# The narrow attentions of an eight-layer model, rebuilt around bf16 leading parts and two-head steps

**Trace summary.** One profiled execution on the slowest core, in us unless ns is written; L12 is line 12 of the kernel. 1 busy time (PEld: TensorE's weight loads), 2 busy tenths in 40 slices (PEclk: granted clock), 3 DMA queues, 4 the chain that ended last, 5 costly groups with the idle time before them and its releaser, 6 DMA issues.

```text
span 413.8 us, 6191 instructions; the slowest of 8 cores (405.5 to 413.8 us)
## 1 busy us (share of the span) xinstructions
PE 350.7 (85%) x2291; PEld 215.4 (52%) x2308; DVE 234.5 (57%) x569; ACT 196.1 (47%) x373; POOL 93.1 (23%) x93
## 2 busy tenths in 40 slices
PE   2738999879778997899987999999749987899885
PEld 0413554326323333789954666666548952455463
DVE  6788731683588514565447455654481136985244
ACT  1346774482258953543344344344244424666432
POOL 8950000020200008900030364554270000000000
PEclk9978999999979998999998699999988997999999
DMA  8699910007880051000094000000400000000000
GB/s 127 176 263 282 344 59 2 0 13 167 217 255 0 2 120 33 3 1 2 0 274 133 0 2 0 2 1 2 155 30 2 2 0 0 2 0 2 2 0 14
DMA packets 8642, 27.78 MB, mean 67 GB/s; under 512 B 1594, under 2 KB 3811, under 8 KB 7940
## 3 DMA queue, kind: packets, MB, share of 16 engines
q1 hardware_dynamic: 8034, 26.01, 22.6%
q10 hardware_dynamic: 578, 1.37, 1.4%
HBM read 25.92 MB, written 1.44 MB: 66 GB/s over the span
## 4 chain that ended last, share of the span: by engine, by line
PE 51%; issue 18%; DVE 17%; ACT 7%; DMA 4%; POOL 1%; SPq 0%; POOLq 0%; DVEq 0%; ACTq 0%
PE ps L732 10%; PE ps L1114 7%; PE ps L747 6%; PE ps L1146 4%; DVE mx L549 3%; PE ps L416 3%; PE ps L469 3%; DMA rows<-in_rows 2%; PE ps L447 2%; DVE xn L161 2%; PE ps L1092 2%; ACT pbuf L520 2%; DVE junk L546 1%; PE ps L446 1%; DMA ks<-k_slots 1%
## 5 line engine op out<-in xcount | busy, mean ns | idle before, releaser
L732 PE MATMUL ps<-xnT,weights_a 128*128 128x256 f32 x192 | 48.1, 403 | 8.0 <-ACT pbuf L770 5.3
L520 ACT ACTIVATE pbuf<-ps 128x512 f32<-128x512 f32 x80 | 44.3, 595 | 17.4 <-PE ps L447 16.5
L167 POOL TENSOR_TENSOR norm_st<-norm_st,half 128x2 f32<-128x2 f32 x8 | 5.6, 696 | 196.4 <-DVE norm_st L150 196.4
L416 PE MATMUL ps<-ks,qs 128*128 128x512 bf16 x85 | 32.9, 424 | 14.9 <-issue 6.7
L732 PEld LDWEIGHTS ps<-xnT,weights_a 128*128 128x128 f32 x192 | 37.5, 202 | 13.8 <-issue 7.3
L447 PE MATMUL ps<-qs,ks 128*128 128x256 bf16 x192 | 38.0, 273 | 0.6 <-ACT pbuf L520 0.5
L1192 ACT ACTIVATE pbuf<-ps 128x512 f32<-128x512 f32 x32 | 19.1, 597 | 38.0 <-PE ps L1114 38.0
L1114 PE MATMUL ps<-weights_b,ks 128*128 128x256 f32 (+1 forms) x128 | 33.0, 404 | 0.0
L1229 DVE TENSOR_REDUCE mx<-ps 128x1 f32<-128x512 f32 x32 | 20.6, 685 | 17.1 <-PE ps L1092 10.3
L469 PE MATMUL ps<-pbuf,vs 128*9 128x256 f32 x384 | 28.7, 381 | 0.0
L1114 PEld LDWEIGHTS ps<-weights_b,ks 128*128 128x128 f32 (+1 forms) x128 | 25.6, 203 | 5.8 <-issue 0.7
(11 more groups left out here) (257 smaller groups left out, 645.8 us busy)
## 6 DMA issues: line engine op xcount, KB each, us to landing
weights_a<-in_ffn_w SPq DMA_DIRECT2D x8, 512.0 KB, 12.8
weights_a<-in_ffn_w SPq DMA_DIRECT2D x2, 2048.0 KB, 13.6
ks<-k_slots SPq DMA_DIRECT2D x9, 384.0 KB, 7.1
wide<-in_wide_w SPq DMA_DIRECT2D x1, 2048.0 KB, 25.4
weights_b<-in_ffn_w SPq DMA_DIRECT2D x4, 512.0 KB, 26.9
weights_a<-in_ffn_w1a SPq DMA_DIRECT2D x4, 512.0 KB, 9.3
weights_a<-in_ffn_w1b SPq DMA_DIRECT2D x4, 512.0 KB, 10.5
k_slots<-kparts SPq DMA_DIRECT2D x9, 128.0 KB, 3.4
```

Source lines behind the costliest of these rows:

```text
L416: pe.matmul(A[q][:, :], c.qs[:, j, q * P:q * P + P], c.ks[:, j, :], start=True, stop=True).then_inc(s["s1"].sem, 1)
L520: act.activation(c.pT[g % 2][:, h % GROUP, 2 * hf:2 * hf + 2, :], scores, ACT.Exp).then_inc(s["exped"].sem, 1)
L732: ins = pe.matmul(c.ps[i % 4][:, g * S:g * S + S], w[:, e, f * P:f * P + P], c.xnT[:, :], start=True, stop=True)
```

**Starting point.**

| what | value |
|---|---|
| time, median of 3 (lowest, highest) | 416.21 us (416.06, 417.08) |
| span of the profiled execution, slowest core | 413.8 us |
| busy: PE, DVE, ACT, POOL | 85%, 57%, 47%, 23% |
| chain that ended last | PE 51%, issue 18%, DVE 17%, ACT 7%, DMA 4% |
| row maxima L546 and L549, 32 a layer | 0.69 us each; one starts 0.61 us after another |
| exponentials L520, 80 in one group | 0.60 us each; two take 1.09 us |
| exponentials of attention 0 | 39.36 to 66.9 us |
| exponentials of attention 1 | 125.22 to 149.2 us |
| exponentials of attention 3 | 354.33 to 388.4 us |

**Computes.**

```python
x = x + _L0_xattn_ref(_layernorm(x), ctx, ctx, mask_Bx1xSxS2, Wq, bq, ...)   # narrow, masked
x = x + _L0_ffn_ref(_layernorm(x), ...)
x = x + _L1_xattn_ref(_layernorm(x), ctx, ctx, mask_BxS2, ...)              # narrow, key mask
x = x + _L1_ffn_ref(_layernorm(x), ...)
x = x + _L2_xattn_ref(...); x = x + _L2_ffn_ref(...)                        # wide attention
x = x + _L3_xattn_ref(_layernorm(x), ctx, fside_1x1xSxS2, ...)              # narrow, biased
x = x + _L3_ffn_ref(...)
# each narrow attention, per head:
scores = q @ k.T / sqrt(8) (+ mask or bias)
attn = softmax(scores); out = concat(attn @ v) @ Wo
```

**Modification.** Row maxima are taken from the product of the leading bf16 parts alone, in matmuls over 32 partition rows, two heads on different rows, straight from `qparts` and `kparts`: they need neither the query slots nor the key slots. The heads are handled two a step. GpSimd splits the maxima in two bf16 parts, TensorE writes them transposed into rows 96 and 97 of the bank that holds the slots of those two heads, and one ScalarE copy moves slots and shift together. The rows that pick the shift are constant -1 rows of `ks`. The weights are put in head order on the chip. The second scores follow one step behind the maxima (three in attention 0), and the work that gets keys of the next layer ready on VectorE stands behind the maxima. The mask of attention 1 is also added in the maxima. The diff, cut:

```diff
-SHIFT_ROW = 96
-SHIFT_ROWS = 3 * GROUP
-MASK_ROW = SHIFT_ROW + SHIFT_ROWS
+SHIFT_ROW = PARTS * PART_ROWS
+SHIFT_PARTS = 2
+MASK_ROW = SHIFT_ROW + SHIFT_PARTS
...
+def head_at(n):
+    return GROUP * (n % GROUP) + n // GROUP
...
     def load(self, sp, heads, signal):
         c = self.core
+        to, of = (w.rearrange("r (g i) t -> r g i t", i=GROUP) for w in (c.ks[:, :, :], c.kd))
         for block in range(PARTS):
-            sp.dma_start(c.ks[block * PART_ROWS:block * PART_ROWS + PART_ROWS, heads, :], c.kd[:, heads, :]).then_inc(signal.sem, 16)
+            sp.dma_start(to[block * PART_ROWS:block * PART_ROWS + PART_ROWS, :, heads, :], of[:, :, heads, :]).then_inc(signal.sem, 16)
...
+    def head_rows(self, eng, i):
+        c, s = self.core, self.s
+        eng.wait_ge(*s["q_p0"].at(1))
+        return eng.tensor_scalar(c.qz[:, i, :], c.qparts[:, 0, :], c.own[:, i:i + 1], None, ALU.mult)
...
+    def shifts(self, pe, b):
+        c, s = self.core, self.s
+        pe.wait_ge(*s["m_ready"].at(b + 1))
+        for k in range(2):
+            for q in range(QC):
+                at = k * S + q * P
+                ins = pe.matmul(c.ps[7][SHIFT_ROW:SHIFT_ROW + SHIFT_PARTS, at:at + P], c.mparts[:, q, 2 * b + k, :], c.identb[:, :],
+                                start=True, stop=True, skip_group_check=True)
+        ins.then_inc(s["m_tr"].sem, 1)
+    def gpsimd(self, pool):
+        c, s = self.core, self.s
+        for b in range(HP):
+            pool.wait_ge(*s["maxed"].at(4 * b + 4))
+            m, parts = c.mx[:, :, 2 * b:2 * b + 2], c.mparts[:, :, 2 * b:2 * b + 2, :]
+            high = parts[:, :, :, 0:1].rearrange("p q n o -> p q (n o)")
+            pool.tensor_copy(high, m).then_inc(s["m_high"].sem, 1)
+            pool.wait_ge(*s["m_high"].at(b + 1))
+            pool.tensor_tensor(parts[:, :, :, 1:2].rearrange("p q n o -> p q (n o)"), m, high, ALU.subtract).then_inc(s["m_ready"].sem, 1)
+    def leading(self, pe, u):
+        c, s = self.core, self.s
+        b, q = divmod(u, QC)
+        wait(pe, s["maxed"], 2 * u - 2)
+        for k in range(2):
+            j, i = (2 * b + k) % GROUP, (2 * b + k) // GROUP
+            if q == 0 and k == 0:
+                pe.wait_ge(*s["qz"].at(i + 1))
+            r = slice(PART_ROWS * j, PART_ROWS * j + PART_ROWS)
+            ins = pe.matmul(c.ps[2 * (u % 2) + k][:, :], c.qz[r, i, q * P:q * P + P], self.k16[r, :], start=True, stop=True)
+        ins.then_inc(s["s1"].sem, 1)
+    def scores(self, pe, n, hf):
+        c, s = self.core, self.s
+        i, h, bank, R = 2 * n + hf, head_at(n), c.ps[4 + hf], self.rows
+        if i >= 2 and self.on_dve(i - 2):
+            wait(pe, s["biased"], self.dve_blocks(i - 1))
+        else:
+            wait(pe, s["exped"], i - 1)
+        for k in range(2):
+            kc, o = 2 * hf + k, bank[:, k * S:k * S + S]
+            extra = [c.mcol[:, kc, :]] if self.masked else \
+                [c.fcol[:, m, kc, :] for m in range(3)] if self.biased and not self.on_dve(i) else []
+            for m, e in enumerate(extra):
+                pe.matmul(o, c.identb[:, :], e, start=(m == 0), stop=False)
+            ins = pe.matmul(o, c.ks[0:R, h, kc * P:kc * P + P], c.qs[0:R, n, :], start=not extra, stop=True)
+        ins.then_inc(s["s2"].sem, 1)
...
+    def values_at(self, step, second):
+        g, part = divmod(step - self.lag - 2, 2)
+        return [(g, 2 * part + second)] if 0 <= g < GROUPS else []
+    def steps(self):
+        return range(HP + self.lag + 2)
...
+        for j in self.steps():
+            if j < HP:
+                self.leading(pe, 2 * j)
+            if j == 0:
+                self.slots(pe, 0)
+            if 1 <= j <= HP:
+                self.shifts(pe, j - 1)
+            for g, kc in self.values_at(j, 0):
...
+                self.values(pe, g, kc)
+            if j < HP:
+                self.leading(pe, 2 * j + 1)
+            b = j - L
...
+            if 0 <= b < HP:
+                pe.wait_ge(*s["slots_cp"].at(b + 1))
+                if 2 * b == GROUP:
+                    pe.wait_ge(*self.kv.s["ks_rest"].at(16 * PARTS))
+                self.scores(pe, 2 * b, 0)
+                self.scores(pe, 2 * b, 1)
+            if 1 <= j < HP:
+                self.slots(pe, j)
+            for g, kc in self.values_at(j, 1):
+                self.values(pe, g, kc)
+            if 0 <= b < HP:
+                self.scores(pe, 2 * b + 1, 0)
+                self.scores(pe, 2 * b + 1, 1)
...
+        for j in self.steps():
...
+            if 1 <= j <= HP:
+                act.wait_ge(*s["m_tr"].at(j))
+                act.activation(c.qs[0:MASK_ROW, 2 * j - 2:2 * j, :], c.ps[7][0:MASK_ROW, :].rearrange("p (h q) -> p h q", h=2),
+                               ACT.Copy).then_inc(s["slots_cp"].sem, 1)
+            if 0 <= j - L < HP:
+                exponentials(j - L)
...
+                for u in (2 * j, 2 * j + 1):
+                    dve.wait_ge(*s["s1"].at(u + 1))
+                    q = u % QC
+                    for k in range(2):
+                        n = 2 * j + k
+                        wait(dve, s["maxed"], 2 * u + k - 1)
+                        dve.tensor_tensor_reduce(c.junk[:, k, :], c.ps[2 * (u % 2) + k][:, :], other[q], 1.0, -3.4e38, ALU.add, ALU.max,
+                                                 c.mx[:, q, n:n + 1]).then_inc(s["maxed"].sem, 1)
...
-        at0 = NarrowAttention(c, 0, n0, kv0)
+        at0 = NarrowAttention(c, 0, n0, kv0, lag=3)
...
+                sp.dma_start(c.attn_w[0][:, 0:2, :], dram["attn_w0"][:, 0:2, :]).then_inc(c.attn_w_in[0].sem, 16)
...
+                pool.wait_ge(*m["mcol_in"].at(16))
+                pool.tensor_scalar(c.mcol[:, :, :], mcolraw, 0.0, -BIG, ALU.is_equal, ALU.mult).then_inc(c.mcol_done.sem, 1)
+                pool.wait_ge(*c.mcol_done.at(1))
+                pool.memset(c.ks[r, :, :].bitcast(F32), pair_of_bf16(-1.0)).then_inc(c.shift_rows.sem, 1)
+                pool.wait_ge(*c.shift_rows.at(1))
+                at0.gpsimd(pool)
...
                 at1.project_vector(dve)
+                at1.vector_max(dve)
                 kv3.vector(dve)
                 f3.index(dve)
-                at1.vector(dve)
+                at1.vector_out(dve)
```

More of the change, by code:

```diff
@@ L347, in project_vector @@
         dve.tensor_tensor(c.qparts[:, 2, :], c.qrest[:, :], c.qparts[:, 1, :], ALU.subtract).then_inc(s["q_split"].sem, 1)
[L348 to L351, removed]
+        for i in range(1, GROUP):
+            self.head_rows(dve, i).then_inc(s["qz"].sem, 1)
     def slots(self, pe, b):
         c, s = self.core, self.s
-        if b >= len(self.slot_banks):
-            pe.wait_ge(*s["slots_cp"].at(b - len(self.slot_banks) + 1))
+        wait(pe, s["slots_cp"], b)
@@ L359, in slots @@
         for k in range(2):
-            for n in range(3):
+            for n in range(PARTS):
                 if b == 0 and k == 0:
                     pe.wait_ge(*(s["q_p0"].at(1), s["ch"].at(2), s["q_split"].at(1))[n])
[L364 to L368, removed]
@@ L370, in slot_bank @@
-    def slot_bank(self, b):
-        return self.core.ps[self.slot_banks[b % len(self.slot_banks)]]
-    def gpsimd(self, pool, before):
-        c, s = self.core, self.s
[L376 to L385, removed]
+                pe.matmul(c.ps[7][PART_ROWS * n:PART_ROWS * n + PART_ROWS, k * S:k * S + S], c.pick[:, head_at(2 * b + k), :],
+                          c.qparts[:, n, :], start=True, stop=True, skip_group_check=True)
@@ new lines, in values @@
+    def values(self, pe, g, kc):
+        c, s = self.core, self.s
+        if kc == 0:
+            pe.wait_ge(*s["exped"].at(8 * g + 7))
+            wait(pe, s["u_cp"], g)
+        if kc == KC // 2:
+            pe.wait_ge(*s["exped"].at(8 * g + 8))
+        for i in range(GROUP):
+            ins = pe.matmul(c.ps[6][32 * i:32 * i + DH + 1, 0:S], c.vs[self.layer][:, kc, head_at(GROUP * g + i), :],
+                            c.pT[g % 2][:, i, kc, :], start=(kc == 0), stop=(kc == KC - 1), skip_group_check=True)
+        if kc == KC - 1:
+            ins.then_inc(s["pv"].sem, 1)
@@ L388, in tensor @@
         pe.wait_ge(*c.picks.at(PART_SLOTS))
[L389 to L429, removed]
+        for j in self.steps():
[6 more added lines that the diff above has]
+            for g, kc in self.values_at(j, 0):
+                if g == 0 and kc == 0:
+                    pe.wait_ge(*self.kv.s["v_cp"].at(1))
+                self.values(pe, g, kc)
+            if j < HP:
+                self.leading(pe, 2 * j + 1)
+            b = j - L
+            if b == 0:
@@ L450, in tensor @@
-            if j % GROUP == 0 and GROUP <= j <= HEADS:
-                u = j // GROUP - 1
-                pe.wait_ge(*s["m3_ready"].at(u + 1))
-                wait(pe, s["m_cp"], u)
-                for q in range(QC):
-                    ins = pe.matmul(M[SHIFT_ROW:SHIFT_ROW + SHIFT_ROWS, q * P:q * P + P], c.m3[:, q, :], c.identb[:, :],
```

(41 more changed lines are left out.)

387 lines of the change are left out of this document (179 added, 208 removed).

**Predicted.** It took the narrow attentions as bound by their entry, a TensorE, VectorE and ScalarE loop, and their exit; gains of 10 + 4 + 5 = 19 us take 416.2 to 397 us, range 388 to 408 with 8 chances in 10.

**Effect.** Change in run time: +3.0%.

The changed kernel takes 427.63 us (median of 4 runs, 427.06 to 428.18) against 416.13 (4 runs, 413.56 to 417.08) for the kernel before on the same chip: a ratio of 1.0298, 95% interval 1.0269 to 1.0327. It is slower by 11.5 us. The forecast was 397 us.

A forecast was written before the change was run, and what follows sets the result against it.

The forecast's parts named there:

- the cost of a two-head step: Narrow attentions' loop: 2.7 us a step in attention 0's entry, 3.5 in attention 1, 4.6 in attention 3.
- the entry of attention 0: Before attention 0's exponentials: maxima need only the projections, start near 19 us; first exponential at 28 to 30, not 39.36.
- Attention 0 starts its exponentials 10 us sooner, at 28 to 30.: Attention 0: first exponential from 39.36 to 28 to 30 us, last from 66.9 to about 57; 10 us off the path.
- three steps of maxima: Attention 0's entry: three steps of two heads at about 2.7 us each, four maxima 0.61 us apart, before the first exponential.
- From there the pace of before holds, 27.5 us for 16 heads.: Attention 0's exponentials: same pace as before, 27.5 us for 16 heads, so the last moves to about 57 us.
- Attention 1 takes 3.5 us a step, attention 3 4.6; 28 and 37 us.: Eight steps each: attention 1 28 us against 24, gaining about 4; attention 3 37 against 34.1, keeping about 5.
- The first exponential of attentions 1 and 3 comes 7 to 8 us sooner.: Entries of attentions 1 and 3: 7 to 8 us sooner, maxima not waiting for slots, two heads before the first shift.
- The exits are unchanged.: Ends of the narrow attentions, after the exponentials: no change in time claimed.
- The way to the slower side that the forecast named: All 24 steps: GpSimd's two operations, transpose and copy exposed, steps 1.5 us longer, 36 us lost, about 425; slower: 0.06.
- -10, -4 and -5: Forecast gains in us for attention 0, attention 1 and attention 3, 19 us in sum.

**Why the prediction of 397 us was wrong.**

**Main cause.** A step of two heads in the new order takes longer than two heads did. The stretches from first to last exponential of the three narrow attentions went from 27.6, 23.9 and 34.1 us to 31.0, 30.7 and 41.7, 17.8 us more, of which the shorter entries of attentions 1 and 3 (from the query projection to the first exponential, 14.3 to 8.8 us and 15.5 to 9.5) pay back only 11.5. The largest single piece is one copy: finished value sums were copied out by ScalarE only behind all four exponentials of a step, and TensorE's next value matmuls waited 9.2 us in all for it (0.0 before). With that copy alone put between the second and the third exponential the kernel took 419.6 us in place of 427.6, against 415.5 to 416.1 for the kernel before: 7.4 us of the 11.5 by the differences to the kernel before.

The two steps of the forecast that failed are the cost of a two-head step (27.5, 28 and 37 us were forecast for the three stretches, 31.0, 30.7 and 41.7 measured, 10.9 us of the miss) and the entry of attention 0 (first exponential at 28 to 30 us forecast, 38.0 measured, about 9 us).

The rest of the longer step is spread. In attention 3 on core 2, by windows of the stretch, TensorE was busy 31.1 of 34.1 us before and 33.8 of 41.6 after:

```profile
352.00:386.10 34.10, 31.13 (x282) 17.36 (x282) 23.79 (x64) 22.54 (x38) 0.00 (x0) 1.00 0.01 2
...
356.30:397.90 41.60, 33.83 (x342) 19.00 (x340) 25.70 (x64) 23.72 (x42) 2.41 (x12) 0.97 0.00 1
```

(The first line is the kernel before, the second the one after; from the left: stretch, its length, busy us of PE, PEld, DVE, ACT and POOL, the granted clock.) That is 2.7 us more work: by line the slot matmuls take 3.0 us in the stretch and took none, as they were done in the entry, and 24 of the 32 first-score matmuls lie in it, where it was 18. And it is 4.8 us more idle time: TensorE waits 3.7 us ahead of the bias matmuls for the copy of slots and shift and 2.3 ahead of the value matmuls, neither of which it did before. With the scores of attentions 1 and 3 put three steps behind the maxima the first of those waits went and a step took 4.56 us of pure TensorE work in place of 5.17, but the entries grew by 6 us each and the kernel took 434.8 us. So the work moved from the entry, where TensorE had room, into the loop, where it had little.

**"Attention 0 starts its exponentials 10 us sooner, at 28 to 30."** Half right, and the largest single miss. The maxima did start at 17.5 us (19 was expected), but the first exponential came at 38.0. VectorE idled 4.3 and 5.8 us between the first maxima: GpSimd had the mask conversion (3.6 us) and the filling of the constant rows (3.5 us) ahead of the split, and TensorE had sixteen value projections (3.8 us) inside the second step. The forecast counted three steps of maxima and not the other work that stands ahead of the first exponential of attention 0. Freeing the steps of it, by moving it ahead of them, brought only 2.6 us of entry and 425.2 us in all, as the maxima then began at 24.9 us. Even so the first exponential came only about 4 us before that of the kernel before (35.5 against 39.6 us, medians), so 6 of the 10 us were not there. Eight of the sixteen projections belong to attention 1; whether the entry shrinks when they stand behind the first exponential was not tried.

**"From there the pace of before holds, 27.5 us for 16 heads."** Wrong: 31.0. With the value sums copied early it was 29.4. Of what is left, one part is that TensorE ran the first step slowly: mask and score matmuls that take 0.27 us each later, and took 0.27 from the first one on in the kernel before, took 0.39 to 0.42 up to 41 us. They start 0.21 us apart in place of 0.11, so the sixteen of them cost an estimated 1.6 us, a loss of the clock that the forecast did not have here either.

**"Attention 1 takes 3.5 us a step, attention 3 4.6; 28 and 37 us."** The direction was right, the sizes were too small: 30.7 and 41.7 us. The forecast for attention 1 left out the clock. After a thin entry (TensorE busy 1.8 and 2.6 us of 4 on core 2) the granted clock was at its half level, 1.2 GHz, for 17 us around the first three steps; in the kernel before it was 1.00 in the whole stretch of exponentials. On the two of five cores that filler matmuls in the entry kept at full clock the stretch was 27.4 us, close to the 28 of the forecast; the kernel with the fillers took 424.7 us. The Trainium skill, page "TensorE: Matmul & The Clock Gate", section "Loop structure matters more than you think", says that the loop nest decides whether matmuls stay warm and that a long wait for a DMA between them lets the clock fall; this trace shows a fall with short waits for other engines (0.96 and 1.10 us for VectorE, 1.16 for GpSimd) between the matmuls of the entry. The kernel with the weights of attention 3 asked for sooner had the same three waits, TensorE busy 3.5 to 4.0 of each 4 us ahead of them, and the same fall. For attention 3 the term of 4.6 us a step, 37 in all, was TensorE's work without the two waits for ScalarE: the kernel with the scores three steps behind the maxima, where the wait for the slots is gone, took 36.9 us.

**"The first exponential of attentions 1 and 3 comes 7 to 8 us sooner."** Nearly right: 5.5 and 6.0 us.

**"The exits are unchanged."** Wrong by 3.4 us, 1.1 to 1.2 in each attention, from the same late copies: with the value sums copied early they were 5.8, 5.8 and 5.3 us, as before (5.6, 5.5, 5.5).

**Not in the forecast at all: the gap ahead of attention 1,** 4.7 to 8.4 us. These are medians of five cores; the means are 6.2 and 8.0, as two cores had the long gap before too. The weights for the keys of attention 3 are asked for behind the key transfers of attention 1, whose issue had grown, and both TensorE and GpSimd had work on those weights ahead of attention 1. With these weights asked for sooner the gap was 3.1 us, but the kernel gained only 1 to 3 us of the 5.3.

**The way to the slower side that the forecast named** gave about the right time, 425 us, by the wrong mechanism. It priced GpSimd's two operations of a step at 0.70 us each, exposed. They take 0.215 us each, and of TensorE's waits for them, 8.7 us in the whole kernel on the slowest core, 4.96 are one wait in the entry of attention 0, and attention 3 has 1.2 in all.

In sum, from the medians of the stretches: attention 0, -1.3 for its first exponential, +3.4 and +1.1; gap +3.7; attention 1, -5.5, +6.8 and +1.2; attention 3, -6.0, +7.6 and +1.1; between 1 and 3, -0.6: +11.5 us, the measured difference, where the forecast had -10, -4 and -5. Medians need not add up: with means over the same five cores the sum is 11.2, the gap grows by 1.8 and not 3.7, and the entries of attentions 1 and 3 give 6.0 and 5.9. What stays open is how much of the remaining 14 us of longer exponentials (29.4, 30.3 and 40.2 with the value sums copied early) could go by another order. No kernel had the early copy of value sums together with the sooner weights, the freed entry and the fillers, so whether the new order can beat the kernel before is not shown. A second bank for slots and shift, which would take the 0.53 us wait out of each step of attention 3 without a longer lag, was not tried. The 3 us between the gain of a stretch and the gain of the kernel, seen with the sooner weights, is also open: the stretch between attentions 1 and 3 differs by up to 7.5 us between cores of one execution (176.5 to 184.0 us in the changed kernel).

**What to carry to other kernels.**

When steps are merged and the entry is shortened, list everything that each engine has in its order for one step, the copies of finished results too, and ask what stands behind what: a copy of 0.37 us placed behind four exponentials cost 7 to 8 us here. Work that moves from an entry into the loop is paid at the loop's price, so compare the busy share of the bottleneck in both (31.1 of 34.1 us in the loop before left little room). The Trainium skill, page "Perfetto Trace Analysis", section "Optimization Strategy", advises to take the gaps on the engine of interest and find which instruction ends them; here that is the last column of the value matmuls, "9.2 <-ACT turn L553", in the profile after, and the edit it points at was the best single one.

**What the runs showed of the hardware that was not expected.**

- GpSimd's small operations are far apart in price: the 0.70 us row (128x2, L184) is a power, while a subtraction of 128x4 into bf16 and the cast before it took 0.215 us each. A row's cost can't be carried to another operation by its shape.
- The clock differs between cores of one execution. With the filler matmuls in the entries, cores 4 and 5 stood at 1.00 from 117 to 141 us; cores 0, 2 and 3 ran the same program and fell to half for about 7 us, though TensorE had been busy 3.0 to 3.7 of each 4 us ahead of it, by the windows from 117 us on.
- In the entry of attention 0 sixteen f32 value projections took 3.78 us, 0.24 each, while the granted clock reads 1.00; with the weights of attention 3 asked for sooner, eight of the same line and shape took 1.05 us at 108.45, 0.13 each. The mask and bias matmuls of the same kernel (L435) took 0.42 us each at 37 us and 0.27 at 50, the row at 1.00 in both places; in attention 3, at 355.6 us, one took the same 0.42 with the row at 0.50.

```profile
37.31 0.42 PE L435 MATMUL ps<-masks,identb 128*128 128x256 bf16 x1
...
355.58 0.42 PE L435 MATMUL ps<-wide,identb 128*128 128x256 bf16 x1
```

So up to 41 us the clock row of core 2 does not show TensorE's speed, and the durations do.
